# A new timetable for the convolution pass inside the scan loop

### Which function is being tuned?

```python
x = _layernorm(src, ln1_g, ln1_b) @ w_in + b_in                  # 256 -> 512 channels
x = conv_general_dilated(x, conv_w, ..., feature_group_count=Dn) + conv_b
x = jax.nn.gelu(x).reshape(B, L, Dn)
dt_raw, Bm, Cm = jnp.split(x @ w_x, [R, R + N], axis=-1)         # R = 16, N = 64
dt = jax.nn.softplus(dt_raw @ w_dt + dt_bias)
dA = jnp.exp(dtt[:, :, None] * A)                                # per token
h = dA * h + (dtt * xt)[:, :, None] * Bt[:, None, :]
y = jnp.einsum('bdn,bn->bd', h, Ct)
```

### What does the change do?

The pieces get other slots. The convolution takes 9 slots for a tile instead of 16, with its three steps in neighbouring slots instead of every fourth. Gelu is issued four slots ahead of its reader instead of two. Quarters are 17 slots long instead of 12, their pieces lie further apart, and two ScalarE pieces that shared a slot (Abs and Relu) have one each. The transfers are moved to match.

```diff
-        CONV, LOW, BC, TURN, QUART, QLEN = 16, 60, 65, 72, 76, 12
+        CONV, LOW, BC, TURN, QUART, QLEN = 9, 37, 43, 50, 55, 17
 sync:
-                    if u == 1 and more:
+                    if u == 7 and more:
                         load_bc(after, 1 - v)
-                    if ahead and u in (1, 3, 5):
-                        load_halo(newer, (u + 1) // 2)
-                    if more and 2 <= u < 9:
-                        store_x(after, 2 * (u - 2), 2 * (u - 1))
+                    if ahead and u < DT - 1:
+                        load_halo(newer, u + 1)
+                    if more and 2 <= u < 7:
+                        store_x(after, PARTS[u - 2], PARTS[u - 1])   # PARTS = (0, 2, 5, 8, 11, 14)
 (store_xg, store_c, store_b, store_steps: units 8, 9, 10, (11, 12, 14) -> 5, 6, 8, (9, 11, 13))
 gpsimd (place_c: unit 8 -> 10; offsets in a quarter):
-  plus, fix 3;  err, sum 4;  dt, dtx 5;  rest 7;  dts2 9;   xs2 at 0 of the next quarter
+  plus, fix 4;  err, sum 6;  dt, dtx 7;  rest 9;  dts2 11;  xs2 at 15
 vector:
-                if 0 <= t < DT and o == 10:
+                if 0 <= t < DT and o == 13:
 tensor:
-                if t < DT and step % 4 == 0 and step < 4 * CK:
+                if t < DT and step < CK:
-                if 0 <= t < DT and o == 7:
+                if 0 <= t < DT and o == 9:
 scalar:
-                if t < DT and s % CONV == TAPS:
+                if t < DT and s % CONV == CK + 1:
-                if s == (DT - 1) * CONV + TAPS + 1:
+                if s == (DT - 1) * CONV + CK + 3:
                     ... Gelu_apprx_tanh
-  abs, relu 1;  exp 2;  ln 3;  dts0 6;  dts1 8;  xs0 9;  xs1 11
+  abs 1;  relu 2;  exp 3;  ln 5;  dts0 8;  dts1 10;  xs0 11;  xs1 14
```

More of the change, by code:

```diff
@@ L1298, in store_y @@
                 sp.dma_start(dst, y_sb[u % 2][:, :, :]).then_inc(y_stored[u % 2], 16)
+            PARTS = (0, 2, 5, 8, 11, 14)
             def row_of_tokens(y, v, more, ahead, further):
@@ L1318, in row_of_tokens @@
                         load_steps(y if u + 2 < NDG else after, (u + 2) % NDG, u % 2)
-                    if ahead and u in (1, 3, 5):
-                        load_halo(newer, (u + 1) // 2)
-                    if more and 2 <= u < 9:
-                        store_x(after, 2 * (u - 2), 2 * (u - 1))
+                    if ahead and u < DT - 1:
+                        load_halo(newer, u + 1)
+                    if more and 2 <= u < 7:
+                        store_x(after, PARTS[u - 2], PARTS[u - 1])
+                    if ahead and u == 5:
+                        store_xg(newer)
+                    if ahead and u == 6:
+                        store_c(newer)
                     if ahead and u == 8:
[L1324 to L1327, removed]
                         store_b(newer)
-                    if ahead and u in (11, 12, 14):
-                        store_steps(newer, (11, 12, 14).index(u))
+                    if ahead and u in (9, 11, 13):
+                        store_steps(newer, (9, 11, 13).index(u))
                     if u > 0:
@@ L1449, in split_steps @@
             def split_steps(n, s):
-                if s == QUART:
+                if s == QUART + 1:
                     pool.wait_ge(row_act, by_act(n, "bs1"))
@@ L1457, in split_steps @@
                 t, o = (s - QUART) // QLEN, (s - QUART) % QLEN
-                if t < DT and o == 3:
+                if t < DT and o == 4:
                     pool.wait_ge(row_act, by_act(n, f"exp{t}"))
@@ L1467, in split_steps @@
                                             ).then_inc(row_pool, 1)
-                if t < DT and o == 4:
+                if t < DT and o == 6:
                     pool.wait_ge(row_act, by_act(n, f"ln{t}"))
@@ L1472, in split_steps @@
                     nc.gpsimd.tensor_tensor(dt[:, :], dt[:, :], lg[:, :], ALU.add).then_inc(row_pool, 1)
-                if t < DT and o == 5:
+                if t < DT and o == 7:
                     pool.wait_ge(row_pool, by_pool(n, f"sum{t}"))
@@ L1484, in split_steps @@
                     last.then_inc(row_pool, 1)
-                if t < DT and o == 7:
+                if t < DT and o == 9:
                     pool.wait_ge(row_act, by_act(n, f"dts0{t}"))
                     nc.gpsimd.tensor_tensor(rest[:, :], dt[:, :], dts[0][:, :], ALU.subtract).then_inc(row_pool, 1)
-                if t < DT and o == 9:
+                if t < DT and o == 11:
                     pool.wait_ge(row_act, by_act(n, f"dts1{t}"))
                     nc.gpsimd.tensor_tensor(dts[2][:, :], rest[:, :], dts[1][:, :], ALU.subtract).then_inc(row_pool, 1)
[L1491 to L1494, removed]
+                if t < DT and o == 15:
+                    pool.wait_ge(row_act, by_act(n, f"xs1{t}"))
+                    part = xs[2][:, :, t * P:(t + 1) * P]
+                    nc.gpsimd.tensor_tensor(part, x_rest[:, :, :], xs[1][:, :, t * P:(t + 1) * P], ALU.subtract
                                             ).then_inc(row_pool, 1)
@@ L1503, in row_of_tokens @@
                         fan_step(y, u, j)
-                        if u == NDG // 2 and j < 2 * NG and more:
+                        if u == 10 and j < 2 * NG and more:
                             place_c(y + 1, 1 - v, j // NG, j % NG)
@@ L1663, in row_steps @@
                             wait(pe, row_dve, by_dve(n - 1, "x_rest3"))
-                    kx = ORDER[step // 4]
+                    kx = ORDER[step]
                     lo, hi = max(0, 1 - kx), min(W, W + 1 - kx)
@@ L1669, in row_steps @@
                             conv_diag[:, kx, g, :], x_halo[:, g, :, lo + kx - 1:hi + kx - 1],
-                            start=step == 0, stop=step == 4 * (CK - 1), skip_group_check=True)
-                    if step == 4 * (CK - 1):
+                            start=step == 0, stop=step == CK - 1, skip_group_check=True)
+                    if step == CK - 1:
                         last.then_inc(row_full, 1)
@@ L1801, in row_steps @@
                                          ACT.Copy).then_inc(row_act, 1)
-                if s == TURN + 3:
+                if s == QUART - 1:
                     act.wait_ge(row_dve, by_dve(n, "b_rest"))
@@ L1815, in row_steps @@
                                          ).then_inc(row_act, 1)
+                if o == 2:
                     nc.scalar.activation(dt[:, :], row_ps[:, 0:T], ACT.Relu, bias=dt_bias[:, t:t + 1]
                                          ).then_inc(row_act, 1)
-                if o == 2:
+                if o == 3:
                     act.wait_ge(row_act, by_act(n, f"abs{t}"))
                     nc.scalar.activation(ex[:, :], ex[:, :], ACT.Exp, scale=-1.0).then_inc(row_act, 1)
-                if o == 3:
+                if o == 5:
                     act.wait_ge(row_act, by_act(n, f"exp{t}"))
                     nc.scalar.activation(lg[:, :], ex[:, :], ACT.Ln, bias=1.0).then_inc(row_act, 1)
-                if o == 6:
+                if o == 8:
                     act.wait_ge(row_pool, by_pool(n, f"dt{t}"))
@@ L1827, in row_steps @@
                     nc.scalar.activation(dts[0][:, :], dt[:, :], ACT.Copy).then_inc(row_act, 1)
-                if o == 8:
+                if o == 10:
                     act.wait_ge(row_pool, by_pool(n, f"rest{t}"))
                     nc.scalar.activation(dts[1][:, :], rest[:, :], ACT.Copy).then_inc(row_act, 1)
-                if o == 9:
+                if o == 11:
                     act.wait_ge(row_full, full(n, f"xt{t}"))
@@ L1837, in row_steps @@
                                          ACT.Copy).then_inc(row_act, 1)
-                if o == 11:
+                if o == 14:
                     act.wait_ge(row_dve, by_dve(n, f"x_rest{t}"))
```

### What does the profiler show before the change?

The page is one execution under the profiler, slowest core; times in us unless marked ns, Lnnn a source line. Parts: engine busy times, 40 slices in busy tenths (PEclk is TensorE's granted clock), DMA queues, the critical chain, the costliest instruction groups (busy, mean ns, idle before and its releaser), DMA issues. The chain is left out here.

```text
span 25042.3 us, 562231 instructions
## 1 busy us (share of the span) xinstructions
PE 20929.7 (84%) x141828; PEld 10594.3 (42%) x141828; DVE 19911.2 (80%) x24115; ACT 17085.7 (68%) x48102; POOL 9754.7 (39%) x22607
## 2 busy tenths in 40 slices
PE   8777777776688888888888888888888888888877
PEld 5455555554233333333333333333333333333444
DVE  4566666665599998999998989899999999999733
ACT  3343443443688888888888888888888888888521
POOL 0000000001455555555555555555555555555311
PEclk9888888888899999999999999999999999999988
DMA  4322222222222222222222222222222222222233
GB/s 149 108 74 72 73 73 72 73 73 63 54 51 51 51 51 51 51 52 50 51 51 50 51 50 51 50 52 51 52 52 51 52 51 52 51 51 45 56 106 100
DMA packets 4264333, 1545.17 MB, mean 62 GB/s; under 512 B 3422705, under 2 KB 4064882, under 8 KB 4260995
## 3 DMA queue, kind: packets, MB, share of 16 engines
q1 hardware_dynamic: 4260995, 1507.12, 27.3%
HBM read 996.62 MB, written 509.55 MB: 60 GB/s over the span
## 5 line engine op out<-in xcount | busy, mean ns | idle before, releaser
L1560 DVE TENSOR_TENSOR_SCAN s_hs<-s_dA,s_wB_ps 128x480 f32<-128x480 f32 x14336 | 15341.6, 1134 | 1589.9 <-ACT s_wB_ps L1747 1389.4
L1757 ACT ACTIVATE s_dA<-s_dt_ps,s_A_sb 128x224 f32<-128x224 f32 x28672 | 10583.1, 473 | 643.0 <-DVE s_hs L1560 616.6
L1621 PE MATMUL s_wB_ps<-s_x_diag,s_b_rows 126*128 126x224 bf16 x28672 | 7142.6, 396 | 471.5 <-DVE s_hs L1560 411.4
L1634 PE MATMUL s_dt_ps<-s_dt_rows,s_pick 72*128 72x448 bf16 x14336 | 4761.5, 382 | 1605.0 <-ACT s_dA L1757 1540.0
L1409 POOL TENSOR_TENSOR s_own<-s_fan,s_mask 128x224 f32<-128x224 f32 x3584 | 2244.8, 626 | 6668.9 <-ACT s_fan L1769 6658.0
L1621 PEld LDWEIGHTS s_wB_ps<-s_x_diag,s_b_rows 126*128 126x128 bf16 x28672 | 2751.4, 115 | 4527.7 <-DVE s_hs L1560 2673.4
L1647 PE MATMUL s_fan_ps<-s_hs,s_c_cols 128*32 128x224 f32 x57344 | 3792.3, 381 | 2.7 <-DVE s_hs L1560 2.7
L1634 PEld LDWEIGHTS s_dt_ps<-s_dt_rows,s_pick 72*128 72x128 bf16 x14336 | 1786.3, 125 | 3995.8 <-ACT s_dA L1757 3483.4
L1747 ACT ACTIVATE s_wB_ps<-s_hs 128x64 f32<-128x64 f32 x5376 | 1625.3, 302 | 1530.9 <-PE s_wB_ps L1621 1519.3
L1647 PEld LDWEIGHTS s_fan_ps<-s_hs,s_c_cols 128*32 128x32 f32 x57344 | 1736.9, 111 | 1352.7 <-issue 816.7
L942 ACT ACTIVATE b_probs<-b_scores,b_neg_max 128x256 f32<-128x256 f32 x1568 | 720.7, 472 | 2045.9 <-DVE b_neg_max L699 2045.9
(11 more groups left out here) (194 smaller groups left out, 20965.5 us busy)
## 6 DMA issues: line engine op xcount, KB each, us to landing
s_x_diag<-XR SPq DMA_DIRECT2D x6272, 36.0 KB
s_x_halo<-XI SPq DMA_DIRECT2D x672, 224.0 KB, 3.9
b_k_sel<-KT SPq DMA_DIRECT2D x1568, 64.0 KB, 1.9
b_v_sel<-VN SPq DMA_DIRECT2D x1568, 64.0 KB, 2.2
DTR<-s_dts SPq DMA_DIRECT2D x1344, 56.0 KB
XR<-s_xs SPq DMA_DIRECT2D x2352, 32.0 KB, 1.9
s_dt_rows<-DTR SPq DMA_DIRECT2D x896, 84.0 KB
Y<-s_y_sb SPq DMA_DIRECT2D x896, 64.0 KB, 2.2
```

Source lines behind the costliest of these rows:

```text
L1560: nc.vector.tensor_tensor_scan(hs[:, j % RING, i, :, :].rearrange("p d t -> p (d t)"), dA[u % 2][:, st, HP * half + i, :, :].rearrange("p ...
L1621: last = nc.tensor.matmul(by_time[:, 1 + TAU * g:1 + TAU * g + TAU, :], b_rows[v][:, (NG * st + g) * PAIRS_B + p, :], x_diag[u % 2][:, :, ...
L1634: nc.tensor.matmul(dt_ps[:, f % 2, 0:T].rearrange("p (d n) -> p d n", d=2), pick[:, 2 * f // QD, :], dt_rows[v][:, d:d + 2, :], start=True ...
L1757: step = nc.scalar.activation(dA[u % 2][:, :, :, d, 1:SL].rearrange("n s p t -> n p s t"), dt_ps[:, f % 2, i * T // 2:(i + 1) * T // 2].re ...
```

### What were the times without the change?

| what | value |
|---|---|
| profiled execution: its own time / its span | 25044.08 us / 25042.3 us |
| busy share of the span: PE, DVE, ACT, POOL | 84%, 80%, 68%, 39% |
| span from 12000 to 15000 us: PE, DVE, ACT, POOL busy | 2635.04, 2716.69, 2518.38, 1577.41 us |
| scans in that stretch (256 make a row) | 2518, or 9.84 rows, 305 us each |
| DVE busy from 12190 to 12310 us (four quarters of one row) | 102.31 of 120 us |
| longest ends of DVE's waits, 12000 to 15000 us | 245.2 us on ACT L1747, 14.8 us on PE L1621 |
| one quarter on ACT: table load and Ln at L1823 | 1283 ns and 577 ns |
| next exponential's table load at L1757 | 1283 ns |
| other seven ACT pieces of a quarter | 601 to 677 ns each |

### What was predicted before the run?

VectorE's scans were taken to set the pace. Savings of 6.8 us (quarters) and 1.5 us (gelu), less 3.2 us (convolution), gave net 5.1 us in each of 54 rows, 275 us of 25045 us: 24775 us, between 24540 and 25050 us.

### What happened to the run time?

About level: a run takes 0.48% more time than it did.

The changed kernel takes 25195.15 us (median of 5 runs, 25160.31 to 25213.02), against 25049.75 us before (median of 5 runs). The ratio is 1.0048, with a 95% interval from 1.0035 to 1.0061: slower, by 145 us of the medians, or about 120 us by the ratio. The prediction was 24775 us and faster.

A forecast was written before the change was run, and what follows sets the result against it.

The forecast's parts named there:

- VectorE sets the pace, and its waits end with ScalarE's seed: Scan loop: VectorE's scans busy 2696.3 of 3000 us; 245.2 of 283.5 us idle before them end with ScalarE's seed.
- Quarters: The four quarters of a row: wider spacing cuts each one's loss from 4.4 to 2.7 us, 6.8 us saved a row.
- Gelu's reader four slots away: At gelu: TensorE no longer meets the late result, 1.5 us saved of 5.8 us; gelu and its loads stay.
- Neighbouring convolution steps: Convolution on TensorE: three steps of 0.97 us in neighbouring slots cost 0.8 us for each of four tiles, 3.2 us.
- The way to the other side: Convolution: TensorE can't absorb neighbouring steps or a halo load is late; 2.5 us lost per tile, about 25140 us; slower: 0.16.
- a halo load that lands late: Convolution: a halo load late at its new slot, one of two ways for every tile to lose 2.5 us.
- SyncE's denser transfers: Transfers issued by SyncE: though denser, they should still land in time; no cost was charged.

### Why was the prediction wrong?

The kernel became 0.48% slower, where 1.1% faster was forecast. The main cause is where the convolution's steps on TensorE landed. A row of tokens is scanned in 128 slots of about 2.1 us, and in every odd slot TensorE also does a contraction of 1.0 us. Before, all twelve steps of a row (0.95 us each) stood in even slots; the change put six of them into odd slots, where the next slot's scan input comes late and VectorE loses 0.44 to 0.84 us each time. With the steps moved back to even slots, in the same stretch of the changed kernel, and their evictions by two slots at most, it took 24972 us: 223 us less than the changed kernel, and 0.4% less than the kernel before. The prediction charged too little for this, but its largest miss is what it hoped for from the quarters: of the 7.5 us a row between the forecast (5.1 us saved) and the outcome (2.4 us lost), 5.2 us are there, 1.9 us in the convolution, and the rest in the small terms.

**VectorE sets the pace, and its waits end with ScalarE's seed.** Right as a reading, and it hid the cause. The seed is only the last link: in a gap of the convolution's new timetable ScalarE itself waited 1.31 us for TensorE's scan input, and VectorE 0.87 us for ScalarE. Reading "ends with ACT" as "ACT is short of time" drew attention to the quarters and away from TensorE.

**Quarters: 1.7 us saved in each, 6.8 us in a row.** This term failed. Measured by the scans' start times, the four quarters lost 20.8 us before and 19.2 us after, 1.6 us saved. The prediction knew that the lump of two table loads and the logarithm, 3.1 us in one place, stays, but took over a third of the loss to come from pieces that stand too close. With the logarithm replaced by an exponential, so that both loads go, the old quarters lost 9.7 us and the new ones 7.1 us in a row. So more than half of the quarters' loss hangs on the two loads (11.1 us before, 12.1 us after, in one run each), and of the rest the new spacing takes 2.6 us. The new quarters also start in slots 55, 72, 89 and 106, two of them odd. At 89, the second slot of a unit of 8, the quarter's first piece on TensorE, the projection of dt, meets a contraction, and 1.40 us are lost in that slot, nothing in the slot where the third quarter began before. That is more than the 1.1 us by which the third quarter became slower (5.83 us from 4.70 us), while the other three gained 0.8 to 1.0 us each. That the projection is the cause is argued from its slot; no run moved it alone, and in slot 55, odd too but the last of its unit, the same piece lost nothing.

**Gelu's reader four slots away: 1.5 us saved.** Right in direction, 0.9 us measured (9.4 to 8.5 us from gelu to the quarters). Gelu's own lump, two loads and 1.70 us, still loses 2.3 us in its slot (2.6 before), and the granted clock still averages 0.53 over the second slot after it.

**Neighbouring convolution steps: 0.8 us for each tile, 3.2 us in a row.** Mis-sized and given the wrong reason. The stretch lost 5.1 us more than before, 4.4 us of them in the six odd slots with a step. That steps follow each other was not needed for it: in the kernel before, with the steps moved to slots 1, 5 and 7 of 16, none next to another, the stretch lost 5.8 us more and the kernel took 25338 us (1.011 times the kernel before, 1.0092 to 1.0127). What sets the price is the other work of the same engine in the same slot: the changed kernel's even steps, four of them right behind another step, lost 0.03 us at most. Crowding raises the price of an odd step: with free slots around it, and not in a unit's slot 1, it lost 0.19 to 0.55 us, and with a step just before it 0.76 to 0.83 us.

**The way to the other side: 2.5 us lost for every tile.** The mechanism named there, that TensorE can't absorb the steps, was in part the true one (it could absorb those in even slots), at half its price (1.3 us a tile). The outcome was slower because the gains were small: 2.6 us in place of 8.3. The other half of it, a halo load that lands late, didn't happen: from 12000 to 15000 us of the changed kernel TensorE waited for no transfer. That SyncE's denser transfers would still land in time was right.

### What carries over to other kernels?

When pieces are hung onto a periodic loop, look at what each engine already does in each phase of the period before choosing a slot. A piece of 0.95 us was free in one phase and cost up to 0.84 us in the other, and the share of busy time averaged over both (about 88% on TensorE) doesn't tell them apart. Spread pieces only after asking what the largest indivisible one costs: here two table loads, and what followed from them, made more than half of the quarters' loss. And where a wait ends with a short link such as a seed, go one step further back before naming the engine that is short of time.

### What did the runs show of the hardware?

A short stall costs twice. At gelu in the kernel before, TensorE waited 3.32 us for ScalarE, and over the second slot after it the granted clock averaged 0.53 (rows 2 to 51), which is almost all at 1.2 GHz instead of 2.4; four matmuls of the scan input took 1.67 us there instead of 0.93. In the same rows the clock averaged 0.55 to 0.61 in the second slot after each quarter's logarithm. With the loads gone it was 0.98 or more there in the timetable before and 1.00 in the changed one; the quarters' lowest values were then 0.83, in slot 97, and 0.85, in slot 89, where the changed kernel's third quarter starts. How much of a quarter's 3 us the clock makes and how much the loads themselves wasn't separated.

The clock also fell where no stall was long. In 8 of the 50 rows of the changed kernel it went to 0.50 (1.2 GHz) about 0.4 us before slot 89 and stayed there for the whole slot, though TensorE's longest wait in the 8 us before was 0.49 us. Slot 89 then lost 3.3 us, and 0.93 to 0.96 us in the 37 rows at full clock; one such row shows the contraction (L1649) and the projection of dt (L1699) there, at 1.72 and 1.86 us, where each takes 1.0 us in rows at full clock:

```profile
12283.05 0.55 PE L1623 MATMUL s_wB_ps<-s_x_diag,s_b_rows 126*128 126x224 bf16 x2 [0.49 <-DVE s_hs L1562]
...
12285.02 1.72 PE L1649 MATMUL s_fan_ps<-s_hs,s_c_cols 128*32 128x224 f32 x16
...
12286.68 1.86 PE L1699 MATMUL s_row_ps<-s_dt_low,s_wdt_sb 16*128 16x448 f32 x2
```

So of the 1.40 us that slot 89 loses on average, about 0.94 us are lost at full clock and the rest comes from the rows in which the clock fell.

A load of the activation table took 1.28 us here, and the next instruction started 0.02 us after its end (load at 12255.95 us, logarithm at 12257.25 us, in a quarter of the changed kernel). The Trainium skill, "ScalarE: Activation LUTs", section "What ACT_TABLE_LOAD costs", gives 1283 ns for the load, which the trace confirms, and adds about 1380 ns of drain for every switch, of which this trace shows nothing between the load and the next instruction.
